# A decoder layer: the first projection block split in the attention stage, cross attention's first operands loaded in the projection stage, last stores waited for a stage later

## The edit

The first block's split moves from the start of `attention_to_queries` to the end of `self_attention`, into spare room of `k_stack` and `v_sb`. The semaphores of the attention's output stores, of the query stores and of the new loads live across stages; the projection waits for the attention's stores before its third block's load, and cross attention waits for the query stores in its third unit. `v_sb` is kept until the feed-forward stage ends, and its room holds cross attention's keys of batch 0 and the causal terms, which the projection stage loads after its second block, as well as the feed-forward stage's `a_raw`. The block `keep.close()` after the feed-forward stage clears the semaphores that were kept, with a barrier.

```diff
 def self_attention(...):
                 store(TURNS - 1, UPB - 1)
-                for s in range(2):
-                    sp.wait_ge(out_stored[s], 16 * UNITS // 2)
-                sp.wait_ge(next_a_loaded, 16)
...
                     if last:
                         normalize_last(i, UPB - 1)
+                        dve.wait_ge(first_high, 1)
+                        dve.tensor_tensor(first_l, next_a, first_h.bitcast(F32), ALU.subtract).then_inc(first_low, 1)
...
+                        if ends(i, w):
+
+                            act.wait_ge(next_a_loaded, 16)
+                            act.activation(first_h, next_a, ACT.Copy).then_inc(first_high, 1)
                         raw_out(i, w)
 def attention_to_queries(...):
                 store_x1(0, 0)
+                for s in range(2):
+                    sp.wait_ge(attn_stored[s], 16 * B * (H // 4) * BPB // 2)
                 load(2, 0)
...
                 body(0, 0, False)
                 body(0, 1, False)
+                sp.wait_ge(keys_set, 1)
+                for dst, source in cross_loads:
+                    sp.dma_start(dst, source).then_inc(cross_loaded, 16)
...
                 for s in range(2):
                     sp.wait_ge(x1_stored[s], 16 * NBLK // 2)
-                sp.wait_ge(q_stored[0], 16 * Q_DMAS * NBLK // 2)
-                sp.wait_ge(q_stored[1], 16 * Q_DMAS * NBLK // 2 - 32)
-                sp.wait_ge(last_stored, 32)
+                sp.wait_ge(cross_loaded, 16 * len(cross_loads))
...
+                pool.wait_ge(proj_done, TPB)
+                pool.memset(cross_keys, 0.0).then_inc(keys_set, 1)
+                pool.wait_ge(keys_set, 1)
                 for n in range(0, NBLK):
...
-                split(0, 0)
+                dve.sem_inc(a_low, 1)
                 residual(0, 0)
...
-                split(0, 0)
+                act.sem_inc(a_high, 1)
                 split(0, 1)
...
+                    parts = (first_h, first_l) if first(i, u) else (a_h[:, u], a_l[:, u])
 def cross_attention(...):
                 load_q(0)
-                load_scores_k(0)
-                sp.dma_start(ident[:], eye).then_inc(consts_loaded, 16)
                 sp.dma_start(ident_bf[:], eye_bf).then_inc(consts_loaded, 16)
-                sp.dma_start(mq[:].rearrange("p b t k -> p (b t k)"), mask_q).then_inc(consts_loaded, 16)
+                sp.dma_start(ident, eye).then_inc(consts_loaded, 16)
                 load_q(1)
                 load_transposed_k(0)
...
                     elif u == 2:
                         load_scores_k(1)
+                        for s, n in zip(earlier_stored, Q_STORED):
+                            sp.wait_ge(s, n)
...
-                pool.memset(ks_stack[ROWS:TOP + 1].bitcast(F32), 0.0).then_inc(ones_set, 1)
+                pool.memset(ks_stack[1][ROWS:TOP + 1].bitcast(F32), 0.0).then_inc(ones_set, 1)
...
-                pe.wait_ge(consts_loaded, 48)
+                pe.wait_ge(consts_loaded, 32)
 def decoder_layer(...):
+    cross_loads = [(keys[0:3 * HD].bitcast(F32), xk_parts[:, 0]), (mask_sb.rearrange("p b t k -> p (b t k)"), mask_q)]
...
+        keep.close()
         selected_experts(...)
```

More of the change, by code:

```diff
@@ L414, in self_attention @@
 def self_attention(nc, q_hi, q_lo, k_hi, k_lo, v_rows, eye, attn_t, k_stack, v_sb, wo_t, wq_t, next_w, next_raw, next_h, next_l, next_a,
-                   dens_rows, recip_rows):
+                   first_h, first_l, dens_rows, recip_rows, out_stored):
     HEADS = 4
@@ L487, in self_attention @@
         last_inverted, last_normalized = sem("last_inverted"), sem("last_normalized")
-        out_stored = [sem(f"out_stored{s}") for s in range(2)]
+        first_high, first_low = sem("first_high"), sem("first_low")
         next_w_copied, next_w_loaded, next_a_loaded, next_high, next_low = (
@@ L566, in load_v @@
                     b, g = quad // QUADS, quad % QUADS
-                    sp.dma_start(v_sb[:, buf], v_quads[b, g]).then_inc(v_loaded[buf], 16)
+                    sp.dma_start(v_sb[:, buf].bitcast(F32), v_quads[b, g]).then_inc(v_loaded[buf], 16)
                 def reciprocals(i, w):
@@ L742, in weighted_values @@
                     for j in range(HEADS):
-                        mm = pe.matmul(ps_pv[j * HD:(j + 1) * HD], v_sb[:, w // BPB, k, j * HD:(j + 1) * HD],
+                        mm = pe.matmul(ps_pv[j * HD:(j + 1) * HD], v_sb[:, w // BPB, k, j * HD:(j + 1) * HD].bitcast(F32),
                                        probs[:, k % RING, j], start=(k == 0), stop=(k == KT - 1))
@@ L966, in _, with attention_to_queries @@
                 body(TURNS - 1, True)
-def attention_to_queries(nc, x_rows, attn_t, w_h, w_l, first_a, bq_cols, eye, x1_rows, q_parts,
-                         q_out):
+def attention_to_queries(nc, x_rows, attn_t, w_h, w_l, first_h, first_l, bq_cols, eye, x1_rows, q_parts, q_out,
+                         attn_stored, stored, cross_loads, cross_keys, cross_loaded):
     with ExitStack() as ctx:
@@ L1004, in attention_to_queries @@
         group_done, group_high, group_low = (sem(f"c_{n}") for n in ("group_done", "group_high", "group_low"))
-        q_stored = [sem(f"q_stored{s}") for s in range(2)]
-        last_stored = sem("q_last_stored")
+        q_stored, last_stored = stored[0:2], stored[2]
         x1_stored = [sem(f"x1_stored{s}") for s in range(2)]
+        keys_set = sem("keys_set")
         Q_DMAS = 2 * (P // HD)
@@ L1111, in split @@
                         dve.wait_ge(proj_done, count(i, u, TPB, -TPB))
-                    raw = first_a if first(i, u) else a_raw[:, u]
-                    dve.tensor_tensor(a_l[:, u], raw, a_h[:, u].bitcast(F32), ALU.subtract).then_inc(a_low, 1)
+                    dve.tensor_tensor(a_l[:, u], a_raw[:, u], a_h[:, u].bitcast(F32), ALU.subtract).then_inc(a_low, 1)
                 def residual(i, u):
@@ L1183, in split @@
                 def split(i, u):
-                    if not first(i, u):
-                        act.wait_ge(a_loaded[u], i * 16 + 16 * u)
+                    act.wait_ge(a_loaded[u], i * 16 + 16 * u)
                     if not (isinstance(i, int) and i == 0):
                         act.wait_ge(proj_done, count(i, u, TPB, -TPB))
-                    act.activation(a_h[:, u], first_a if first(i, u) else a_raw[:, u], ACT.Copy).then_inc(a_high, 1)
+                    act.activation(a_h[:, u], a_raw[:, u], ACT.Copy).then_inc(a_high, 1)
                 def transposed(i, u, tiles):
@@ L1217, in _ @@
                 PARTS = ((0, 0), (0, 1), (1, 0))
-                a, w, xt = (a_h, a_l), (w_h, w_l), (xt_h, xt_l)
+                w, xt = (w_h, w_l), (xt_h, xt_l)
                 def project(i, u):
+                    parts = (first_h, first_l) if first(i, u) else (a_h[:, u], a_l[:, u])
                     pe.wait_ge(a_low, count(i, u, 1, 1))
@@ L1227, in project @@
                             for c in range(DC):
-                                mm = pe.matmul(ps_p[:, t % 2], a[x][:, u, c, t * P:(t + 1) * P], w[y][:, 0, c],
+                                mm = pe.matmul(ps_p[:, t % 2], parts[x][:, c, t * P:(t + 1) * P], w[y][:, 0, c],
                                                start=(n == 0), stop=(n == 3 * DC - 1))
@@ L1270, in cross_attention @@
 def cross_attention(nc, q_parts, xk_parts, xv_rows, pad_row, pad_scaled, mask_q, mask_k, eye, eye_bf, attn_t, weights_ahead,
-                    x1_rows, next_x, next_h, next_l):
+                    x1_rows, next_x, next_h, next_l, early, earlier_stored):
     HEADS = 4
@@ L1292, in cross_attention @@
         kt_stack = sb("xkt_stack", [TOP, B, H, SC], F32R)
-        ks_stack = sb("xks_stack", [TOP + 1, B, H, SC], F32R)
+        ks, mq, early_rows, ident_r = early
+        ks_stack = [ks, sb("xks_stack", [TOP + 1, H, SC], F32R)]
         q_stack = sb("xq_stack", [TOP + 1, BUFS, HEADS, BLK], F32R)
@@ L1296, in cross_attention @@
         ones = sb("xones", [KH, HD])
-        mq = sb("mq_sb", [P, B, TPB, SC], BF16)
         mk = sb("mk_sb", [P, B, 2, BLK], BF16)
@@ L1302, in cross_attention @@
         max_parts = sb("xmax_parts", [P, TPB, 2 * HEADS], F32R)
-        row_parts = sb("xrow_parts", [2 * HEADS, 2, BLK], F32R)
-        ident = sb("xident", [P, P])
-        ident_r = sb("xident_r", [P, P], F32R)
+        row_parts = [early_rows, sb("xrow_parts", [2 * HEADS, BLK], F32R)[:]]
         ident_bf = sb("xident_bf", [P, P], BF16)
         attn_raw = sb("xattn_raw", [P, 2, BLK])
+        ident = attn_raw[:, 0, 0:P]
         sums = sb("xsums", [P, 2, BLK])
@@ L1334, in cross_attention @@
         out_stored = [sem(f"xout_stored{s}") for s in range(2)]
+        Q_DMAS = 2 * (P // HD)
+        Q_STORED = (16 * Q_DMAS * NBLK // 2, 16 * Q_DMAS * NBLK // 2 - 32, 32)
         def exists(u):
@@ L1364, in load_scores_k @@
                 def load_scores_k(b):
-                    sp.dma_start(ks_stack[0:ROWS, b].bitcast(F32), xk_parts[:, b]).then_inc(ks_loaded[b], 16)
```

(57 more changed lines are left out.)

## The computation

```python
x = x + self_attention(layernorm(x), w_qkv, w_out)
x = x + cross_attention(layernorm(x), ctx, Wq, bq, Wk, bk, Wv, bv, Wo, bo)   # causal mask and padding mask
x = x + moe_feed_forward(layernorm(x), ...)                                  # shared block, top-1 expert per chosen token
```

## The kernel as it stood

| what | value |
|---|---|
| time, median of 3 runs | 3115.16 us (3112.65 to 3118.74) |
| profiled execution, its own time | 3110.86 us |
| its span in the profile | 3108.7 us |
| TensorE busy (PE) | 2907.8 us, 94% |
| VectorE busy (DVE) | 2079.6 us, 67% |
| ScalarE busy (ACT) | 1608.4 us, 52% |
| GpSimd busy (POOL) | 1738.8 us, 56% |

### Its profile

How to read it: one execution, slowest core, us unless ns; L and a number is a source line. 1 busy time by engine, 2 the same in 40 slices (tenths; PEclk the granted TensorE clock), 3 DMA queues, 4 the chain that set the end, 5 groups by cost and what they waited for, 6 DMA issues and landing times. The chain is left out here.

```text
span 3108.7 us, 41598 instructions
## 1 busy us (share of the span) xinstructions
PE 2907.8 (94%) x15224; PEld 1723.7 (55%) x15224; DVE 2079.6 (67%) x3794; ACT 1608.4 (52%) x2998; POOL 1738.8 (56%) x747
## 2 busy tenths in 40 slices
PE   8999799999999999999999999979969997999577
PEld 5888455555555555555555555437845553777433
DVE  4332587777777777777777777635638896677423
ACT  2222066666676666667676776733216674222211
POOL 0000178989898989898989898830020101334366
PEclk9999599999999999999999999989979998999789
DMA  7544835465566565665655656356665563333451
GB/s 228 184 173 152 217 80 119 96 141 129 118 137 130 119 136 113 133 133 113 140 127 120 131 114 145 79 136 199 191 154 142 142 161 114 138 135 109 150 181 41
DMA packets 179536, 427.52 MB, mean 138 GB/s; under 512 B 30189, under 2 KB 51598, under 8 KB 156236
## 3 DMA queue, kind: packets, MB, share of 16 engines
q1 hardware_dynamic: 153158, 275.92, 30.7%
q0 software_dynamic: 24288, 145.27, 22.6%
q10 hardware_dynamic: 1888, 3.67, 0.3%
HBM read 180.69 MB, written 118.79 MB: 96 GB/s over the span
## 5 line engine op out<-in xcount | busy, mean ns | idle before, releaser
L825 DVE TENSOR_REDUCE part_max<-ps_s 128x1 f32<-128x512 f32 x2048 | 1270.6, 683 | 369.2 <-PE ps_s L713 369.1
L925 ACT ACTIVATE probs<-ps_st 128x512 f32<-128x512 f32 x2048 | 1057.9, 602 | 491.5 <-PE ps_st L732 481.9
L660 POOL TENSOR_TENSOR added<-added,probs 128x2048 f32<-128x2048 f32 x251 | 1168.3, 4654 | 72.0 <-ACT probs L925 48.8
L732 PE MATMUL ps_st<-q_stack,k_stack 98*128 98x512 f32 x2048 | 864.7, 425 | 10.4 <-ACT probs L925 9.1
L713 PE MATMUL ps_s<-k_stack,q_stack 96*128 96x512 f32 x2048 | 826.5, 410 | 16.8 <-DMA k_stack<-k_lo 16.8
L732 PEld LDWEIGHTS ps_st<-q_stack,k_stack 98*128 98x128 f32 x2048 | 386.6, 189 | 518.8 <-ACT probs L925 369.3
L743 PE MATMUL ps_pv<-probs,v_sb 128*32 128x512 f32 x4096 | 546.6, 606 | 0.0
L713 PEld LDWEIGHTS ps_s<-k_stack,q_stack 96*128 96x128 f32 x2048 | 396.1, 194 | 111.5 <-DVE part_max L825 30.9
L668 POOL DMA_DIRECT2D probs<-probs x128 | 110.8, 866 | 181.2 <-PE ps_pv L743 176.7
L743 PEld LDWEIGHTS ps_pv<-probs,v_sb 128*32 128x32 f32 x4096 | 80.7, 108 | 162.8 <-ACT probs L925 136.5
L660 POOL TENSOR_TENSOR added<-probs 128x2048 f32<-128x2048 f32 x32 | 146.7, 4583 | 10.4 <-ACT probs L925 10.2
(11 more groups left out here) (286 smaller groups left out, 3543.4 us busy)
## 6 DMA issues: line engine op xcount, KB each, us to landing
probs<-probs POOLq DMA_DIRECT2D x128, 1024.0 KB, 7.1
q_stack<-q_hi SPq DMA_DIRECT2D x64, 256.0 KB, 6.1
k_stack<-k_hi SPq DMA_DIRECT2D x64, 256.0 KB, 5.7
xq_stack<-q_parts SPq DMA_DIRECT2D x32, 512.0 KB, 5.0
q_parts<-k_stack SPq DMA_DIRECT2D x60, 256.0 KB, 3.9
x_in<-in_x_rows SPq DMA_DIRECT2D x8, 1024.0 KB, 8.2
q_hi<-qk_h_out SPq DMA_DIRECT2D x8, 1024.0 KB
q_lo<-qk_l_out SPq DMA_DIRECT2D x8, 1024.0 KB, 6.2
```

The costliest lines, as they stand in the source:

```text
L660: pool.tensor_tensor(added[:, w % 2], left, probs[:, k % RING], ALU.add).then_inc(added_up, 1)
L732: pe.matmul(ps_st[:, n % BANKS], k_stack[0:TOP, w // BPB, j, k * P:(k + 1) * P], q_stack[:, w % 4, j], start=True, stop=True).then_inc(ite ...
L825: dve.tensor_reduce(part_max[:, s:s + 1], ps_s[:, (w * SLOTS + s) % BANKS], AX.X, ALU.max)\
L925: act.activation(probs[:, k % RING, j], ps_st[:, n % BANKS], ACT.Exp, scale=SCALE).then_inc(item_used, 1)
```

## On the chip

New time over old: 0.9969, so close to no change.

| | before | after |
|---|---|---|
| time, median of 12 runs each, taken side by side | 3115.14 us (3110.83 to 3128.49) | 3106.92 us (3100.29 to 3114.00) |
| ratio | | 0.9969, 95% interval 0.9959 to 0.998 |
| profiled execution, its own time / span | 3110.86 / 3108.7 us | 3114.0 / 3112.0 us |

The kernel became faster by 0.31%, which is 9.7 us of 3115 (6.2 to 12.8; the two medians of the table differ by 8.2). The profiled execution of the changed kernel happens to be the slowest of its twelve, and that of before took as little as the fastest of its twelve, so the two spans must not be subtracted. In the changed kernel's trace the attention's last reciprocal already starts 3.6 us later than before (2067.81 against 2064.20), after 20 us, from 2040 on, with a granted TensorE clock of 0.74, where before had 0.92. What follows is read as distances between events of one trace.

What follows compares the result with a forecast made beforehand. The prediction held that only the two stage borders, where TensorE stands still, can move the end. Its terms summed as 3 + 9 - 1 = 11 us, taking 3115.2 to 3104 us, range 3098 to 3111.

Steps and rivals of the forecast that it cites:

- Between the borders TensorE runs without a break: Inside the projection stage: TensorE was taken to run without a break, so only the two stage borders can move the end.
- First border: From attention to projection: TensorE, idle 12.16 us up to 2076.30, starts near 2072.9, 3.4 us earlier; 3 us counted.
- Second border: From projection to cross attention: TensorE idle 22.83 us; without waiting for the last stores, the stage begins near 2287.5, not 2293.07.
- From the stage's start to the scores: Start of cross attention: the queries' second piece goes out about 1.1 us later and takes about 6.3 us to land.
- Scores 9 us earlier: Start of cross attention: keys and causal terms already there, scores begin near 2295, 9 us earlier.
- What follows moves with the scores: Cross attention after its first scores: the maxima and their rows hang on those scores and move with them.
- One more barrier: 1 us: After the feed-forward stage: one more semaphore clearing and barrier, estimated to add about 1 us.
- The way to a slower kernel that was named: Projection: early loads hold up its own blocks, queries still wait behind stores; near 3122 us; slower by over 0.2%: 0.04.

## Looking back

### Why the prediction was right, and the step of it that failed

The kernel became 9.7 us faster (6.2 to 12.8) where 11 us was forecast, and both borders between stages gave their part. **The main cause is that TensorE's two standstills became shorter: with the first border's edit alone (the early split) the kernel was 5.0 us faster than before, with the second's alone (the early loads, and the query stores waited for a stage later) also 5.0 us, and with both 9.7 us in one series of runs and 11.5 us in another.** But not all terms of the sum were right: 9 us were put on the second border, where the scores came 6.1 us earlier and 3.9 us of that were left at the stage's end, and that the sum came within 2 us of the measured gain is in part luck. Distances below are counted from the projection's last restart, the last matmul of the projection ahead of which TensorE waited.

- *Between the borders TensorE runs without a break.* Not quite: near the projection's start it waited 0.91, 2.52 and 1.41 us, and ahead of the last restart 1.89 us, before; these waits are alike in the changed kernel, so nothing of the gain hangs on them.
- *First border: TensorE starts 3.4 us earlier, of which 3 us stay.* Right in kind and near in what stays, with two sizes off that cancel. TensorE's gap fell from 12.16 to 7.54 us, by 4.6 us: the turnover between the stages, put at 2 us (and at 2.2 in the sum, as 2070.7 and 2 make 2072.7), took 1.1. More came back than the 0.4 us counted: VectorE waited 9.12 us for the residual rows, whose load still starts with the stage, and in the first trace TensorE 1.70 us for VectorE. On average over the traces 3.4 us were left when the projection ended.
- *Second border: without the wait for the last stores the next stage begins near 2287.5 instead of 2293.07.* This step failed. The stage began 0.75 us earlier, not 5.6 (22.72 us after the last restart, 23.47 before). GpSimd issues two of those stores, and the drain that ends its block took 8.18 us, until 2292.3. Before, it had ended at 2291.1, hidden one microsecond behind SyncE's wait for the stores; with that wait gone, it took its place. With the two stores issued by ScalarE the drain shrank to 1.1 us and the stage began 3.3 us earlier; ScalarE's 5.43 us of issuing was then last. The row that tells this, the drain of 7.78 us on the line that closes the block, stands in the trace of before; the prediction's step does not reckon with it.
- *From the stage's start to the scores: 1.1 us to the load, 6.3 us to land, 7.4 in all.* Right in kind: 6.6 us, against 10.8 before, though what landed last was not the queries but an identity matrix issued behind them. Keys and causal terms, over 1.2 MB, are no longer loaded here. This, and not the wait taken away, is most of what the second border gives.
- *Scores 9 us earlier.* They came 5.0 us earlier in the first pair of traces, 6.1 us on average.
- *What follows moves with the scores.* Not always. When the feed-forward stage began, 6 to 7 us were left in two of the four traces with the early loads and GpSimd's stores, and 1 us in the two others. In these two others TensorE had a granted clock of 0.66 over 20 us of the first units, in the first two 0.91, between its two levels of 1.2 and 2.4 GHz. The clock had been back at its upper level (1.00) and fell to the lower one (0.50) at a wait of 2.6 to 2.9 us for a load of queries, some 24 us after the first scores; it stayed there for about 13.7 us where 1 us was left and for 3.4 us where 6 to 7 were. The Trainium skill, "TensorE: Matmul & The Clock Gate", in Part 1, calls the number of slow matmuls at the start of one and the same kernel "run-variable". These traces agree as far as a slow stretch within a kernel goes: about 5 us lie between them, and what decides it is open.
- *One more barrier: 1 us.* Of the right size or a little too high: GpSimd's idle time before the experts' first instruction was 5.88 and 5.76 us before, and 7.03, 6.63 and 5.75 us after.

By the traces the three terms make 3.4 + 3.9 - 0.7 = 6.6 us, with 0.7 for the barrier as the difference of those means; the timed runs say 6.2 to 12.8. But the feed-forward stage, from its first matmul to the experts' first instruction, was longer by more than that in the traces: 321.0 and 324.3 us before, 325.4 to 328.0 us in the six traces with the change, for a reason that stays open. From the attention's last long reciprocal to the experts' first instruction the traces of before took 874.2 and 879.4 us, those of the changed kernel 875.2, 876.9 and 870.0: only 2.8 us less on average. Part of this lies in which executions were traced: the first two of the changed kernel were the slowest of their series, the first of before was as quick as the fastest of its own. The second trace of before and the third of the changed kernel, taken together, lie nearer the middle (3115.45 and 3104.31 us); between them 9.5 us were gained over this stretch, 3.8 in the projection, 7.3 behind it, and 1.6 lost in the feed-forward stage. So few traces of a kernel whose runs spread over 14 us cannot do more; whether the timed runs keep the scores' 6 us more often than these traces did is open.

The way to a slower kernel that was named, that the early loads hold up the projection's own blocks, did not occur: from the early loads to the last restart TensorE ran without a break, and the projection was as long with the early loads as without (205.95 against 205.40 and 205.64 us with the late split).

### What to carry to other kernels

Before you price the removal of a wait at the end of a stage, look at what every engine does on the line that closes it: a drain that is hidden behind the wait takes its place, and GpSimd's drain after DMAs of its own was 8 us long. An engine whose drain is short can issue the last stores, if it does not take too long to issue them; here that brought the stage forward by 3.3 us, but no gain in time was shown. Loading ahead what does not depend on the stage before is the surer gain: the scores came earlier in every trace, whoever held the border, though in two of them a slower clock took most of it back. And where a change is worth 0.3% and the spread of the runs is 0.4%, measure distances between events in several traces of both kernels; the first pair here had the faster kernel slower by 3.3 us.

### What the runs showed of the hardware

- A drain at the end of a block is not alike on all engines. On GpSimd, with two stores of 256 KB just issued, it took 7.8 to 8.3 us in the seven traces with these stores; with the stores issued by ScalarE 1.1 us. On ScalarE, with its own stores just issued, two or four, it took 0.15 us, and on SyncE in the changed kernel, likewise, 0.007 us.
- ScalarE issued two stores in 1.89 us and four in 5.43 us while SyncE was issuing four others.
- The Trainium skill, "DMA: Bandwidth & Descriptors", in its section "SWDGE vs HWDGE vs iDMA", has descriptors of GpSimd's DMAs written by software and sends plain transfers to SyncE and ScalarE. Here the landing was little different, 7.3 us on GpSimd and 6.6 us on ScalarE in the changed kernel; what the choice cost was the drain.
